# A two-layer graph network kernel: gate projections split around the transposes, the gather and decay stage reordered, a new tail

## The chip, the cores and the metric

One core of a Trainium2 chip runs the whole kernel in one launch. The metric is the device time of that core in microseconds (us), median of three runs.

## What is computed

256 nodes with 512 features go through two layers. The change lies in the last part, a delta-rule memory with four experts, of which each token uses two. Cut to it:

```python
scores = softmax(h @ Wgate); rw, sel = top_k(scores, 2); rw /= sum(rw)
q, k = l2norm(silu(h @ Wq)), l2norm(silu(h @ Wk)); v = silu(h @ Wv)      # 8 heads of 64
beta = sigmoid(h @ Wb); g = -exp(A_log) * softplus(h @ Wa + dt_bias)
...
core = einsum('ble,eblhv->blhv', w_full, o)          # o: the scan over tokens
core = core * rsqrt(mean(core * core) + 1e-05) * o_norm_weight * silu(h @ Wg)
return core.reshape(Bs, Ls, VDIM) @ Wo
```

The result is added to x, and x is the output.

## The kernel before, in words

Every engine has an order written out by hand. `build` holds five program blocks: `sync` (SP, all transfers), `gpsimd` (POOL), `tensor` (PE), `scalar` (ACT) and `vector` (DVE). They meet by counting semaphores `S[name]`; an engine that waits holds everything behind it. `link` and `signal` on DVE also make the engine wait for its own instruction.

Tokens are two chunks of 128 (`NC` = 2), features four chunks of 128 (`FC` = 4). Each token goes to its two experts, which gives 512 pairs in four chunks (`PC` = 4). A float32 product over one feature chunk with 512 columns is issued as two matmul instructions, so a projection of one token chunk (`proj_chunk`, L480) is eight.

The stages that the change and the prediction touch:

- **Gate stage** (L678 to L712). Two token chunks of the sum of two projections go to banks 2 and 3 (L681, L684). DVE adds them to x and normalises (L1523, `norm`; POOL takes the root with its power at L313). `turn` (L460) transposes the normalised chunk on PE and waits until ACT has copied it (L1056). Then the 20 small gate columns (L692) and the key projection follow. From the gate columns DVE, POOL and PE work out the experts, the places of the pairs (L702 to L708, L1573 to L1576), the decay (`vals`) and two halves of a permutation matrix (`permute`, L1564).
- **Gather and decay stage** (L713 to L799). `vals` is permuted to pairs (L757), DVE makes `pv` of it (L1599 to L1603), ACT `a4` and `a0` by an exponential (L1175, L1177). POOL fills six of the eight diagonal matrices from `pv` (L381), ACT two (`diagonals`, L1186). PE transposes a decay row per head into banks 6 and 7 in turn (`decay_row`, L724), DVE scans it (L1612), eight scans. PE gathers normalised keys as high and low part (`gathered`, L715, with `hi` of L1044 and `lo` of L1588), ACT copies them to `kp`, PE multiplies keys by keys (`pair_products`, L733), ACT copies the products (`key_products`, L1181) and POOL or DVE multiplies them with the scan (L387, five heads; L1616, three heads). When all eight are there, PE turns 32-row blocks (L797), and DVE runs a forward substitution of 31 steps (L1630 to L1636). PE's value projection (`value_half`, L748, and L813) lies around L797.
- **Scan over four pair chunks** (L974 to L1008), ending with `to_tokens(2)` and `to_tokens(3)` (L959), which add the outputs into banks 2 and 3.
- **Tail.** PE projects the second chunk of the output gate (L1011); ACT squares the sums (L1281); DVE sums per head (L1699) and adds the constant; ACT takes a square root (L1159, its table loaded at L1277, and another for the Silu at L1285); DVE multiplies by the gate (L1705), takes the reciprocal (L1710) and multiplies by it (L1711). PE turns the chunk (L1014, L1021), ACT copies it out, PE projects (L1025 and, for the second chunk, L1028 by L486), DVE adds to x (L1724) and SP writes each chunk (L233).

Of the kernel before, what the change touches and what calls it, by code (L numbers as in the profile page):

```python
# [18 lines left out]
P = 128  # L19
# [15 lines left out]
E1 = 4  # L35
# [33 lines left out]
def build(nc, d_x, d_edge, d_ew, d_w, d_rows, d_cols, d_gw, d_fw, d_out):  # L69
    with ExitStack() as ctx:  # L70
# [145 lines left out]
        def _(sp):  # L216
            sp.dma_start(edge_i[:, :, :], d_edge).then_inc(S["edges_in"], 16)
# [16 lines left out]
            sp.wait_ge(S["out"], 16 * NC)  # L234
# [9 lines left out]
        KP_BANKS = (1, 4, 3, 5, 1, 3, 6, 7)  # L244
# [9 lines left out]
        QK_BANKS = (7, 2, 1, 3, 6, 7, 2, 1)  # L254
        KT_BANKS = (2, 1, 3, 6)
# [33 lines left out]
        def _(g):  # L289
# [145 lines left out]
            for j in range(PAIR_HEADS):  # L435
                g.wait_ge(S["crow"], j + 1)
                if j % 2:
                    v = (T_b, T_c)[j // 2][:, :].rearrange("p (a c t) -> p c a t", a=2, c=PC)
                    g.tensor_copy(cend[:, :, j - 1:j + 1], v[:, :, :, P - 1]).then_inc(S["cend"], 1)
                for z in range(2):  # L440
                    g.tensor_tensor(kp[:, j, z, :], kp[:, j, z, :], crow(j), ALU.mult).then_inc(S["kqc"], 1)


        @block.tensor
        def _(pe):
# [231 lines left out]
            weight(U_O1)  # L677
            for c in range(NC):  # L678
# [9 lines left out]

            for c in range(NC):
                turn(tm(T_n), c, ("normed", 5 * NC), 3, c)  # L690
                for k in range(FC):
                    last = mm(bank[2][:, c * 20:(c + 1) * 20], fm(F_a)[:, k, c * P:(c + 1) * P],  # L692
                              gw[:, k, G_SM:G_SM + 20], start=(k == 0), stop=(k == FC - 1))
                if c == NC - 1:
                    last.then_inc(S["sm_ps"], 1)
                proj_chunk(fm(F_a), U_DK, bank[4 - c], "dk_ps", c)
# [51 lines left out]
            def value_half(ks):  # L748

                for k in ks:  # L750
                    last = mm(bank[1][:, :], fm(F_a)[:, k, 0:P], wslot(U_DV)[:, k, :], start=(k == 0), stop=(k == FC - 1))  # L751
                return last
# [20 lines left out]
            decay_row(3)  # L773
            gathered(3)
            decay_row(4)
# [4 lines left out]
            decay_row(7)  # L780
            pe.wait_ge(S["kkb"], 2)
            pair_products(2, 0, KK_BANKS, "kk_ps")
            pe.wait_ge(S["kkb"], 4)
            pair_products(3, 0, KK_BANKS, "kk_ps")
            weight(U_DV)
            pe.wait_ge(S["kkb"], POOLED)
            value_half((0, 1))
            for c in range(PC):
                last = tp(bank[2][0:HEADS, c * P:(c + 1) * P], a4[:, c, :], ident[:, :])
# [17 lines left out]
            pe.wait_ge(S["cT"], 1)  # L807
            for k in range(FC):
# [4 lines left out]
                last = mm(bank[2][:, :], fm(F_a)[:, k, P:2 * P], wslot(U_DV)[:, k, :], start=(k == 0), stop=(k == FC - 1))  # L813
# [193 lines left out]
            to_tokens(PC - 2)  # L1007
            to_tokens(PC - 1)  # L1008


            proj_chunk(fm(F_a), U_DG, bank[6], "dg_ps", 1)  # L1011
            pe.wait_ge(S["core"], 1)
            for k in range(FC):
                last = tp(bank[0][:, k * P:(k + 1) * P], tm(T_a)[:, 0, k * P:(k + 1) * P], ident[:, :])  # L1014
            last.then_inc(S["turned_ps"], 1)
            pe.wait_ge(S["turned"], NC * 4 + 1)
            for k in range(FC):
                if k == FC // 2:
# [4 lines left out]
                if k == 0:  # L1023
                    weight(U_DO)
                last = mm(bank[4][:, :], fm(F_a)[:, k, 0:P], wslot(U_DO)[:, k, :], start=(k == 0), stop=(k == FC - 1))  # L1025
            last.then_inc(S["fin_ps"], 1)
            pe.wait_ge(S["turned"], NC * 4 + 2)
            proj_chunk(fm(F_a), U_DO, bank[5], "fin_ps", 1)  # L1028
# [3 lines left out]
        def _(act):  # L1032
# [145 lines left out]
            for n in range(FC):  # L1178
                gathered(n)
# [11 lines left out]

            key_products(0)
            key_products(1)
            diagonals(6)
# [21 lines left out]
            silu(1, T_c, 0, "dv_ps").then_inc(S["silu"], 1)  # L1216
# [5 lines left out]
            silu(2, T_c, 1, "dv_ps").then_inc(S["silu"], 1)  # L1222
# [43 lines left out]
            for c in range(PC):  # L1266
# [9 lines left out]
                if c == 1:  # L1276
                    table(ACT.Sqrt, 3)  # L1277
# [4 lines left out]
            for c in range(NC):  # L1282
                root(csum[:, c * HEADS:(c + 1) * HEADS], 2 + c, 3 + c)
            act.wait_ge(S["dg_ps"], 2)
            A(tm(T_d)[:, 1, :], bank[6][:, :], ACT.Silu).then_inc(S["silu"], 1)  # L1285
            turned(0, 1, 4)
# [3 lines left out]
        def _(dve):  # L1290
# [273 lines left out]
            def permute(c):  # L1564
# [5 lines left out]
            head_sum(F_b, hmx, 0, 0)  # L1570
            dve.wait_ge(S["pos_ps"], 1)
# [8 lines left out]
            normalise(T_b, hmx, 1)  # L1580
            permute(1)
            dve.wait_ge(S["lexp"], 2)
            link(V.tensor_tensor(w, s1, sel[:, :, 0:E1], ALU.mult))
            link(V.tensor_reduce(gmx[:, 1, :], w, AX, ALU.add))
            link(V.reciprocal(gmx[:, 1, :], gmx[:, 1, :]))
            V.tensor_tensor(vals[:, :, 16:16 + E1], w, over(gmx[:, 1, :], E1), ALU.mult).then_inc(S["vals"], 1)
            dve.wait_ge(S["hi"], 1)
            V.tensor_tensor(split[:, 3, :], T_b[:, :], split[:, 2, :].bitcast(F32), ALU.subtract).then_inc(S["lo"], 1)  # L1588

# [4 lines left out]
            link(V.tensor_tensor(first[:, :, :], starts, slots, ALU.is_equal))  # L1594
            link(V.tensor_reduce(forget[:, :], first[:, :, :], AX, ALU.max))
# [8 lines left out]
                                          in1=pv[:, :, 8:16], op0=ALU.mult, op1=ALU.add), "pv", 1)  # L1604
            for h in range(HEADS):
# [17 lines left out]
            for c in range(PC):  # L1623
                ins = V.tensor_tensor_scan(cT[:, c * P:(c + 1) * P], bank[2][0:HEADS, c * P:(c + 1) * P],
                                           identz[0:HEADS, P:2 * P], 1.0, ALU.mult, ALU.add)
            ins.then_inc(S["cT"], 1)
            dve.wait_ge(S["ab_ps"], 1)
            dve.wait_ge(S["zeroed"], 1)
# [74 lines left out]
            def gated(c):  # L1703

                link(V.tensor_tensor(tm(T_a)[:, c, :], bank[2 + c][:, :], tm(T_d)[:, c, :], ALU.mult))  # L1705

            def core(c):

                dve.wait_ge(S["roots"], 2 + c)
                link(V.reciprocal(csum[:, c * HEADS:(c + 1) * HEADS], csum[:, c * HEADS:(c + 1) * HEADS]))  # L1710
                V.tensor_tensor(heads(tm(T_a)[:, c, :]), heads(tm(T_a)[:, c, :]), per_head(csum, c), ALU.mult)\  # L1711
                    .then_inc(S["core"], 1)

            head_squares(0)
            head_squares(1)
            gated(0)
            core(0)
# [50 lines left out]
```

## Time and profile before

| what | value |
|---|---|
| median of 3 runs | 313.15 us (312.38 to 313.25) |
| the profiled execution, its own time | 312.45 us |
| its span, first to last instruction | 310.7 us |
| PE, DVE, ACT, POOL busy | 94%, 63%, 36%, 23% |
| mean granted PE clock | 0.984 |

The profiled execution lies 1.75 us over its span. The page's header says how busy each engine is, its chain how the last instruction came about; the timeline and the chain of waits, asked for short stretches, give starts and durations. A wait stands in brackets behind the instruction that it held. PEclk is the granted clock as a share of full speed.

### The profile page before, as it was taken

What the parts mean: (1) busy time and instruction counts of PE and PEld (TensorE: products, weight loads), DVE (VectorE), ACT (ScalarE), POOL (GpSimd) and SP (SyncE); (2) the same over time, 40 slices, a digit from 0 to 9 for tenths busy, and PEclk for the clock granted to TensorE, in tenths of its full rate; (3) what the DMA queues carried; (4) which work ended last, traced back from release to release, by engine and by line L of the source; (5) the groups of instructions that cost most, each with busy time, mean ns of one, the idle gap of its engine ahead of it and who ended that gap; (6) DMA issues with size and microseconds to landing.
All of it is one profiled execution on the core that took longest, in us unless ns stands there. A gap on an engine that the chain in (4) does not pass through costs nothing.

```text
span 310.7 us, 5434 instructions
## 1 busy us (share of the span) xinstructions
PE 292.5 (94%) x2158; PEld 201.4 (65%) x2158; DVE 196.8 (63%) x507; ACT 112.0 (36%) x226; POOL 72.0 (23%) x111
## 2 busy tenths in 40 slices
PE   2899999999999999999999989799999999999985
PEld 2468586584765774475885455477758768989742
DVE  5586978587998878525060227959799965452271
ACT  6554375021120120212311017828359674231340
POOL 4800000100000000000000005576949994000000
PEclk9999999999999999999999999979899997999999
DMA  6999530123324040343000000000000000000001
GB/s 223 408 404 424 235 135 0 19 119 135 135 96 176 0 136 0 137 135 135 2 0 0 1 0 0 1 2 0 4 0 2 3 6 4 0 3 0 2 0 68
DMA packets 4201, 24.48 MB, mean 79 GB/s; under 512 B 848, under 2 KB 976, under 8 KB 1488
## 3 DMA queue, kind: packets, MB, share of 16 engines
q1 hardware_dynamic: 4176, 24.14, 20.6%
q8 instruction: 17, 0.28, 0.4%
q14 instruction: 8, 0.07, 0.1%
HBM read 23.61 MB, written 0.52 MB: 78 GB/s over the span
## 4 chain that ended last, share of the span: by engine, by line
PE 80%; DVE 10%; ACT 6%; issue 2%; DMA 1%; POOL 0%; SPq 0%; DVEq 0%; ACTq 0%; POOLq 0%
PE bank L486 15%; PE bank L560 7%; PE bank L500 7%; PE wide L500 4%; PE bank L939 3%; PE wide L612 2%; PE wide L486 2%; PE bank L684 2%; PE bank L654 2%; PE bank L681 2%; PE bank L955 2%; PE bank L720 2%; PE bank L751 2%; PE wide L797 1%; PE bank L527 1%
## 5 line engine op out<-in xcount | busy, mean ns | idle before, releaser
L486 PE MATMUL bank<-ring,F_a 128*128 128x512 f32 x96 | 43.4, 596 | 0.9 <-ACT F_a L1099 0.5
L313 POOL TENSOR_TENSOR rstd<-mv,mhalf 128x1 f32<-128x1 f32 x10 | 5.7, 597 | 120.1 <-DVE mv L1308 120.1
L560 PE MATMUL bank<-split 128*128 128x512 f32 x84 | 26.9, 451 | 5.8 <-ACT split L1065 5.7
L486 PEld LDWEIGHTS bank<-ring,F_a 128*128 128x128 f32 x96 | 17.9, 190 | 20.7 <-issue 18.9
L560 PEld LDWEIGHTS bank<-split 128*128 128x128 f32 x84 | 15.9, 200 | 12.0 <-DVE split L1402 6.0
L1056 ACT ACTIVATE F_a<-bank 128x512 f32<-128x512 f32 x8 | 4.8, 597 | 49.8 <-PE bank L464 47.0
L1065 ACT ACTIVATE split<-dst,ewl 128x256 fp32r<-128x256 bf16 x34 | 16.1, 503 | 3.4 <-DVE dst L1400 3.3
L560 PE MATMUL bank<-many 128*128 128x512 f32 x52 | 15.2, 427 | 0.0
L500 PE MATMUL bank<-F_b,ring 128*128 128x256 f32 x64 | 14.3, 382 | 0.0
L500 PE MATMUL wide<-F_a,ring 128*128 128x256 f32 x64 | 14.3, 379 | 0.0
L486 PE MATMUL bank<-ring,F_c 128*128 128x512 f32 x32 | 14.1, 592 | 0.0
L1400 DVE TENSOR_SCALAR dst<-iota_b,edge_f 128x256 bf16<-128x256 bf16 x34 | 9.9, 292 | 5.8 <-ACT split L1065 3.6
L500 PEld LDWEIGHTS wide<-F_a,ring 128*128 128x128 f32 x64 | 12.2, 190 | 2.1 <-issue 0.5
L500 PEld LDWEIGHTS bank<-F_b,ring 128*128 128x128 f32 x64 | 12.0, 190 | 2.0 <-ACT F_b L1050 0.5
L1633 DVE TENSOR_TENSOR bank<-wide,T_n 128x31 f32<-128x31 f32 (+15 forms) x31 | 10.8, 349 | 2.1 <-PE wide L797 1.1
L1402 DVE TENSOR_SCALAR split<-iota_b,edge_f 128x256 fp32r<-128x256 bf16 x34 | 11.8, 348 | 0.0
L1612 DVE TENSOR_TENSOR_SCAN ring<-bank,ring 128x512 f32<-128x512 f32 x8 | 9.8, 1224 | 3.2 <-PE bank L729 2.9
L560 PEld LDWEIGHTS bank<-many 128*128 128x128 f32 x52 | 9.4, 189 | 2.9 <-issue 1.4
L1635 DVE TENSOR_TENSOR T_n<-T_n,bank 128x31 f32<-128x31 f32 (+15 forms) x31 | 10.5, 339 | 1.1
L1415 DVE TENSOR_SCALAR many<-iota_b,edge_f,ewh 128x256 fp32r<-128x256 bf16 x26 | 10.7, 410 | 0.0
L1417 DVE TENSOR_SCALAR many<-iota_b,edge_f,ewl 128x256 fp32r<-128x256 bf16 x26 | 10.7, 410 | 0.0
L486 PEld LDWEIGHTS bank<-ring,F_c 128*128 128x128 f32 x32 | 6.1, 190 | 6.8 <-issue 6.2
(377 smaller groups left out, 643.1 us busy)
## 6 DMA issues: line engine op xcount, KB each, us to landing
ring<-in_weights SPq DMA_DIRECT2D x20, 1024.0 KB, 6.5
rows<-in_rows SPq DMA_DIRECT2D x1, 1548.0 KB, 15.2
xs<-in_x SPq DMA_DIRECT2D x1, 512.0 KB, 3.3
out<-xs SPq DMA_DIRECT2D x2, 256.0 KB, 2.0
fw<-in_fw SPq DMA_DIRECT2D x1, 256.0 KB, 14.3
gw<-in_gw SPq DMA_DIRECT2D x1, 184.0 KB, 15.2
edge_i<-in_edges SPq DMA_DIRECT2D x1, 34.0 KB, 1.8
ew<-in_edge_weights SPq DMA_DIRECT2D x1, 34.0 KB, 1.9
```

Source lines behind the costliest of these rows:

```text
L486: last = mm(b[:, :], act[:, k, c * P:(c + 1) * P], wslot(u)[:, k, :], start=(k == 0), stop=(k == FC - 1))
L500: last = mm((b0, b1)[o // 2][:, (o % 2) * N:(o % 2 + 1) * N], wslot(u)[:, k, o * P:(o + 1) * P], act[:, k, :], start=(k == 0), stop=(k == ...
L560: last = mm(bank[ADJ_BANKS[l][c]][:, :], held[:, 0, c * P:(c + 1) * P], held[:, 1:3, :].rearrange("p w n -> p (w n)"), start=(t == 0), sto ...
L939: last = mm(bank[1][:, h * DH:(h + 1) * DH], XT[:, c * HEADS + h, :], vp[:, c, h * DH:(h + 1) * DH], start=True, stop=True)
L1065: A(few[:, t % BUFS, 2, :], dst1[:, t % DST, :], ACT.Copy, scale=ewl[:, 0, t:t + 1])\
L1400: V.tensor_scalar(dst1[:, t % DST, :], iota_b[:, :], edge_f[:, 1, t:t + 1], None, ALU.is_equal)\
L1402: ins = V.tensor_scalar(few[:, t % BUFS, 0, :], iota_b[:, :], edge_f[:, 0, t:t + 1], None, ALU.is_equal)
L1415: V.tensor_scalar(held[:, 1, :], iota_b[:, :], edge_f[:, 1, t:t + 1], ewh[:, 1, t:t + 1].bitcast(F32), ALU.is_equal, ALU.mult)
L1417: V.tensor_scalar(held[:, 2, :], iota_b[:, :], edge_f[:, 1, t:t + 1], ewl[:, 1, t:t + 1], ALU.is_equal, ALU.mult).then_inc(S["oh1"], 1)
L1612: signal(V.tensor_tensor_scan(MT[:, h, :], bank[DEC_BANKS[h % 2]][:, :], MT[:, h, :], 0.0, ALU.mult, ALU.add), "scan", h + 1)
L1633: link(V.tensor_tensor(part, Ab[:, s_ + 1:B, s_:s_ + 1].to_broadcast([P, rest, w_]), Xb[:, s_:s_ + 1, 0:w_].to_broadcast([P, rest, w_]), A ...
L1635: signal(V.tensor_tensor(Xb[:, s_ + 1:B, 0:w_], Xb[:, s_ + 1:B, 0:w_], part, ALU.subtract), "xrow", s_ + 1)
```

## The change

It has four parts.

1. Gate stage: the first chunk is transposed between the two projections of the second sum, the second chunk ahead of the last step of the key projection; the small gate columns go right behind.
2. Gather and decay stage: the expert weights' four small DVE instructions come ahead of the wait for the places; the second half of the permutation comes ahead of the normalisation; `lo` goes behind `pv`; on ACT the query Silu and the exponential's table come ahead of `hi`, the query Square behind `a0`, and copies 2 and 3 behind the first key products. On PE half of the value projection and `decay_row(0)` come ahead of the gathers, the gathers are spread between the decay rows, and banks 0, 1 and 2 are exchanged to suit.
3. Tail: POOL's power takes the root and the reciprocal at once, in place of ACT's Sqrt and DVE's reciprocal; the second chunk is multiplied by the norm weight and the root first, by the gate last; one step of the gate projection runs ahead of `to_tokens(3)`; the first turned chunk is copied out in halves.
4. The second chunk's last projection, its add and its write go in halves of 256 columns: three writes for two.

Cut to its core:

```diff
-            for c in range(NC):
-                sp.wait_ge(S["fin"], c + 1)
-                sp.dma_start(d_out[:, c, :], xs[:, c, :]).then_inc(S["out"], 16)
+            for n, (c, f) in enumerate(OUT_PARTS):
+                sp.wait_ge(S["fin"], n + 1)
+                sp.dma_start(d_out[:, c, f], xs[:, c, f]).then_inc(S["out"], 16)
...
-        KP_BANKS = (1, 4, 3, 5, 1, 3, 6, 7)
+        KP_BANKS = (1, 4, 3, 5, 2, 3, 6, 7)
...
+            for c in range(NC):
+                ss = csum[:, c * HEADS:(c + 1) * HEADS]
+                g.wait_ge(S["squares"], 3 + c)
+                g.tensor_tensor(ss, ss, mhalf[:, 0:1].to_broadcast([P, HEADS]), ALU.pow).then_inc(S["roots"], 1)
...
+                if c:
+                    turn_last(0)
                 pe.wait_ge(S["aggT"], 2)
...
+            pe.wait_ge(S["turned"], NC * 3 + 1)
+            memory_gates(0)
+            weight(U_DK)
+            for k in range(FC):
+                if k == FC - 1:
+                    turn_last(1)
+                last = mm(bank[4][:, :], fm(F_a)[:, k, 0:P], wslot(U_DK)[:, k, :], start=(k == 0), stop=(k == FC - 1))
+            last.then_inc(S["dk_ps"], 1)
+            pe.wait_ge(S["turned"], NC * 3 + 2)
+            memory_gates(1).then_inc(S["sm_ps"], 1)
...
             last.then_inc(S["vals_ps"], 1)
+            weight(U_DV)
+            value_half((0, 1))
+            pe.wait_ge(S["act_step"], 4)
+            pe.wait_ge(S["a0"], 1)
+            decay_row(0)
             pe.wait_ge(S["hi"], 1)
             pe.wait_ge(S["lo"], 1)
             gathered(0)
-            pe.wait_ge(S["silu"], 2)
+            decay_row(1)
             gathered(1)
-            pe.wait_ge(S["silu"], 4)
-            pe.wait_ge(S["a0"], 1)
-            decay_row(0)
-            gathered(2)
-            decay_row(1)
             decay_row(2)
             pe.wait_ge(S["kp"], 2)
             pair_products(0, 0, KK_BANKS, "kk_ps")
             decay_row(3)
+            gathered(2)
+            decay_row(4)
             gathered(3)
-            decay_row(4)
             decay_row(5)
...
             decay_row(6)
-            decay_row(7)
             pe.wait_ge(S["kkb"], 2)
             pair_products(2, 0, KK_BANKS, "kk_ps")
+            decay_row(7)
             pe.wait_ge(S["kkb"], 4)
             pair_products(3, 0, KK_BANKS, "kk_ps")
-            weight(U_DV)
-            pe.wait_ge(S["kkb"], POOLED)
-            value_half((0, 1))
...
+            gate_second((0,))
             to_tokens(PC - 1)
-            proj_chunk(fm(F_a), U_DG, bank[6], "dg_ps", 1)
+            gate_second((1, 2, 3)).then_inc(S["dg_ps"], 1)
...
+            for half in range(2):
+                f = slice(half * N, (half + 1) * N)
+                for k in range(FC):
+                    last = mm(bank[(5, 3)[half]][:, 0:N], fm(F_a)[:, k, P:2 * P], wslot(U_DO)[:, k, f],
+                              start=(k == 0), stop=(k == FC - 1))
+                last.then_inc(S["fin_ps"], 1)
...
             silu_square(5, T_a, T_d, 0, "dq_ps", 3)
+            silu(6, T_a, 1, "dq_ps").then_inc(S["act_step"], 1)
+            table(ACT.Exp, 2)
             act.wait_ge(S["normal"], 2)
             high(2, T_b)
-            silu_square(6, T_a, T_d, 1, "dq_ps", 4)
-            table(ACT.Exp, 2)
...
             head_squares(0)
+            gated(0, tm(T_d)[:, 0, :])
+            core(0).then_inc(S["core"], 1)
             head_squares(1)
-            gated(0)
-            core(0)
+            gated(1, row(R_ON))
+            link(core(1))
             dve.wait_ge(S["silu"], 8)
-            link(V.tensor_tensor(tm(T_d)[:, 1, :], tm(T_d)[:, 1, :], row(R_ON), ALU.mult))
-            gated(1)
-            core(1)
+            V.tensor_tensor(tm(T_a)[:, 1, :], tm(T_a)[:, 1, :], tm(T_d)[:, 1, :], ALU.mult).then_inc(S["core"], 1)
```

## Rows read from the trace of the kernel before

**Rows 1.** The page: the chain that ended last, shares of the span by engine.

```profile
PE 80%; DVE 10%; ACT 6%; issue 2%; DMA 1%; POOL 0%; SPq 0%; DVEq 0%; ACTq 0%; POOLq 0%
```

**Rows 2.** Timeline, the gate projections: start us, us, instruction, count [idle before <- who ended it].

```profile
185.36 1.07 PE L692 MATMUL bank<-gw,F_a 128*128 128x20 f32 x8 [0.69 <-ACT F_a L1056]
```

**Rows 3.** Chain of waits, 197 to 202 us: start us, us, engine, tile, line.

```profile
197.12 1.28 DVE perm L1566
...
200.13 1.93 PE bank L757 x16
```

**Rows 4.** Timeline, 195 to 207 us, the instructions that the change reorders.

```profile
195.67 1.42 DVE L1561 TENSOR_TENSOR T_b<-T_b,hmx 128x512 f32<-128x512 f32 x2
...
199.67 1.28 ACT L1090 ACT_TABLE_LOAD   x1
...
203.05 0.19 DVE L1603 SCALAR_TENSOR_TENSOR pv<-forget,pv 128x32 f32<-128x32 f32 x1
...
203.32 6.08 POOL L381 TENSOR_TENSOR ring<-ident,pv 128x512 f32<-128x512 f32 x6 [4.84 <-DVE pv L1603]
...
203.54 0.32 ACT L1177 ACTIVATE a<-a,later 128x32 f32<-128x32 f32 x1
...
205.40 0.60 ACT L1164 ACTIVATE kp<-wide 128x512 f32<-128x512 f32 x1 [1.06 <-PE wide L720]
...
206.11 10.13 DVE L1612 TENSOR_TENSOR_SCAN ring<-bank,ring 128x512 f32<-128x512 f32 x8 [2.87 <-PE bank L729]
```

**Rows 5.** Chain of waits, 202 to 238 us, TensorE's groups.

```profile
203.65 1.71 PE wide L720 x4
...
206.01 0.93 PE bank L720 x4
...
206.94 0.44 PE bank L729 x4
...
216.74 1.91 PE bank L751 x4
...
219.09 2.35 PE wide L797 x115
...
223.31 3.34 PE bank L751 x4
...
236.42 1.12 PE bank L738 x16
```

**Rows 6.** Windows: stretch, busy us (count) PE, PEld, DVE, ACT, POOL, then PEclk, DMA share, GB/s.

```profile
203.60:205.30 1.70, 1.70 (x6) 1.20 (x5) 0.00 (x0) 0.74 (x2) 1.70 (x2) 0.50 0.04 10
...
252.00:256.00 4.00, 4.00 (x165) 2.77 (x164) 2.40 (x5) 2.35 (x4) 4.00 (x5) 1.00 0.03 8
```

**Rows 7.** Timeline, the forward substitution's ends and what follows it.

```profile
223.36 0.20 DVE L1633 TENSOR_TENSOR bank<-wide,T_n 128x31 f32<-128x31 f32 x1 [1.11 <-PE wide L797]
...
246.83 2.02 DVE L1636 STREAM_TRANSPOSE Xf<-T_n 128x1024 f32<-128x1024 f32 x1
...
250.16 1.25 PE L897 MATMUL bank<-Xf,ring 32*32 32x32 f32 x64
```

**Rows 8.** Chain of waits, the tail.

```profile
293.70 0.72 PE bank L964 x2
...
297.88 0.70 DVE T_a L1711
...
304.10 3.45 PE wide L486 x8
...
307.58 0.69 DVE xs L1724
```

**Rows 9.** POOL's powers by source line: count, duration ns min/median/max, first and last start.

```profile
L313 POOL TENSOR_TENSOR rstd<-mv,mhalf x10: 547/548/979, 8.7 to 180.5; 128x1 f32<-128x1 f32 x10
...
L347 POOL TENSOR_TENSOR deg<-deg,mhalf x1: 708/708/708, 55.9 to 55.9; 128x2 f32<-128x2 f32 x1
```

**Rows 10.** Windows, after the last write was issued: columns as in rows 6.

```profile
308.90:309.80 0.90, 0.00 (x0) 0.00 (x0) 0.00 (x0) 0.00 (x0) 0.00 (x0) 1.00 0.73 278
```

More of the change, by code:

```diff
@@ L677, in _, with turn_last, memory_gates @@
             weight(U_O1)
+            def turn_last(c):
+                pe.wait_ge(S["normed"], NC * 5 + c + 1)
+                for k in range(FC):
+                    last = tp(bank[c][:, k * P:(k + 1) * P], tm(T_n)[:, c, k * P:(k + 1) * P], ident[:, :])
+                last.then_inc(S["turned_ps"], 1)
+            def memory_gates(c):
+                for k in range(FC):
+                    last = mm(bank[2][:, c * 20:(c + 1) * 20], fm(F_a)[:, k, c * P:(c + 1) * P],
+                              gw[:, k, G_SM:G_SM + 20], start=(k == 0), stop=(k == FC - 1))
+                return last
             for c in range(NC):
@@ L686, in _ @@
                 last.then_inc(S["mix_ps"], 1)
[L689 to L696, printed above, removed]
+            pe.wait_ge(S["turned"], NC * 3 + 1)
+            memory_gates(0)
+            weight(U_DK)
+            for k in range(FC):
+                if k == FC - 1:
[4 more added lines that the diff above has]
+            memory_gates(1).then_inc(S["sm_ps"], 1)
+            proj_chunk(fm(F_a), U_DK, bank[3], "dk_ps", 1)
             weight(U_DQ)
@@ L750, in value_half @@
                 for k in ks:
-                    last = mm(bank[1][:, :], fm(F_a)[:, k, 0:P], wslot(U_DV)[:, k, :], start=(k == 0), stop=(k == FC - 1))
+                    last = mm(bank[2][:, :], fm(F_a)[:, k, 0:P], wslot(U_DV)[:, k, :], start=(k == 0), stop=(k == FC - 1))
                 return last
@@ L812, in _ @@
                     crow_product(1)
-                last = mm(bank[2][:, :], fm(F_a)[:, k, P:2 * P], wslot(U_DV)[:, k, :], start=(k == 0), stop=(k == FC - 1))
+                last = mm(bank[1][:, :], fm(F_a)[:, k, P:2 * P], wslot(U_DV)[:, k, :], start=(k == 0), stop=(k == FC - 1))
             last.then_inc(S["dv_ps"], 1)
@@ L1177, in _ @@
             A(a0[:, :, :], a4[:, :, :], ACT.Copy, scale=later[:, 0:1]).then_inc(S["a0"], 1)
-            for n in range(FC):
-                gathered(n)
+            act.wait_ge(S["act_step"], 4)
+            A(tm(T_d)[:, 1, :], tm(T_a)[:, 1, :], ACT.Square).then_inc(S["silu"], 1)
+            gathered(0)
+            gathered(1)
             def key_products(h):
@@ L1281, in _ @@
                 A(F_b[:, c * 512:(c + 1) * 512], bank[2 + c][:, :], ACT.Square).then_inc(S["core_sq"], 1)
-            for c in range(NC):
-                root(csum[:, c * HEADS:(c + 1) * HEADS], 2 + c, 3 + c)
+            for half in range(2):
+                act.wait_ge(S["turned_ps"], NC * 4 + half + 1)
+                A(fm(F_a)[:, 2 * half:2 * half + 2, 0:P],
+                  bank[(0, 7)[half]][:, half * N:(half + 1) * N].rearrange("p (k n) -> p k n", k=2), ACT.Copy)\
+                    .then_inc(S["turned"], 1)
             act.wait_ge(S["dg_ps"], 2)
             A(tm(T_d)[:, 1, :], bank[6][:, :], ACT.Silu).then_inc(S["silu"], 1)
-            turned(0, 1, 4)
+            act.wait_ge(S["turned_ps"], NC * 4 + 3)
+            A(fm(F_a)[:, :, P:2 * P], bank[1][:, :].rearrange("p (k n) -> p k n", k=FC), ACT.Copy)\
+                .then_inc(S["turned"], 1)
         @block.vector
@@ L1570, in _ @@
             head_sum(F_b, hmx, 0, 0)
+            dve.wait_ge(S["lexp"], 2)
+            link(V.tensor_tensor(w, s1, sel[:, :, 0:E1], ALU.mult))
+            link(V.tensor_reduce(gmx[:, 1, :], w, AX, ALU.add))
+            link(V.reciprocal(gmx[:, 1, :], gmx[:, 1, :]))
+            V.tensor_tensor(vals[:, :, 16:16 + E1], w, over(gmx[:, 1, :], E1), ALU.mult).then_inc(S["vals"], 1)
             dve.wait_ge(S["pos_ps"], 1)
```

74 lines of the change are left out of this document (39 added, 35 removed).

## The prediction

> **What bounds the kernel.** I read the page's chain first: 80% of the chain that ended last is PE [rows 1], so time is won where PE waits or where its order holds another engine up. Then the chain of waits and the timeline of the stretches that the diff touches, 175 to 224 us and 293 us to the end. Four things are to be seen.
>
> - In the gate stage PE idles behind each of the two transposed chunks: the small gate columns wait 0.69 us for ACT's copy, at both chunks [rows 2].
> - Then the bound passes to DVE: PE's vals product starts at 200.13, when the second half of the permutation (1.28 us at L1566, 0.76 at L1567) and four small instructions are done [rows 3]. PE had idled since 198.36.
> - `a0` is ready at 203.86, but the first scan starts at 206.11 [rows 4]: `decay_row(0)` stands behind two gathers of 1.6 and 1.71 us, of which the second is shown [rows 5]. Eight scans take 10.13 us, one every 1.27 [rows 4]. The key products must follow them, so the 32-row blocks start at 219.09 and take 4.3 us in two pieces, the first of 2.35 [rows 5], after which DVE's forward substitution starts at 223.36 [rows 7].
> - In the tail everything is one chain: to_tokens, Square, sums, root, product, transpose, copy, projection, add [rows 8].
>
> **Gate stage: -1.35 us.** The work of PE stays the same, the two waits of 0.69 go. Cover for chunk 0: its norm is ready at 174.93, the first transpose now stands at 175.1, behind the third of four projections, and the copy runs beside the fourth (3.4 us). Cover for chunk 1: it is normalised 3.2 us after its sum, at 182.2; the transpose stands at 182.6, its copy (0.6) ends at 183.7, while the last step of the key projection runs to 183.9. Both fit, the second by 0.2 us. So `sm_ps` and all that hangs on it come 1.35 earlier.
>
> **Vals product: -3.1 us.** The places now arrive at 190.9; the four small instructions ahead of them end at 191.2 and delay them by 0.2. `permute(0)` ends at 194.2, two small ones at 194.65, `permute(1)` at 195.95. Its first instruction took 1.28 us where `permute(0)`'s took 0.50; a memset of 0.95 us on POOL ran beside the slow one, and now that falls behind it, so I take 0.50 (bounds 0.50 and 1.28, no matter for the end). The vals product then waits for nothing but PE itself, which ends the second query projection at 197.0: 197.0 against 200.13. Its 1.93 us give 198.95, and `pv`, ready at 203.24 before [rows 4], comes at 200.1.
>
> **ACT, and a rule against it.** ACT now does the query Silu (197.05 to 197.65) and the exponential's table ahead of `hi`. The load took 1.28 us and the next function came out 0.2 later, 1.5 together [rows 4]: 199.15. `hi` (1.06) ends at 200.2, `a0` (two small ones) at 200.85; `lo` (DVE, 1.22) now waits behind `pv` and ends at 201.5. The row has the duration, so the sum goes by it; a switch that costs more is rival 3. The Trainium skill, ScalarE: Activation LUTs, "What ACT_TABLE_LOAD costs", puts a switch of table at 2.66 us, load and drain together, which is 1.2 more than the row shows and would make the sum 309.8.
>
> **Scans: -4.5 at their start, -3.6 at their end.** PE fills 198.95 to 200.65 with two steps of the value projection, waits for `a0` and gives decay row 0 at 201.5; POOL's first diagonal matrix is there at 201.1 (6.08 us for six), or at the latest 1 us after `lo` lets it run, 202.5. The first scan starts at 201.6 against 206.11. But the gathers now stand between the rows. By 0.93 us for a gather at full clock and 0.44 for a decay row [rows 5], 0.60 for ACT's copy [rows 4] and 1.1 for a group of key products (a later one took 1.12 [rows 5]), PE gives rows 1 to 7 at 202.9, 204.3, 206.1, 207.5, 208.9, 210.65 and 212.2. Row 3 waits for gather 1, its copy and the first key products; rows 6 and 7 stand behind such products too. So the last scan runs 212.25 to 213.5, DVE's three multiplications (1.88 in all) end at 215.4 and POOL's last at 214.6. The blocks start at 215.45 against 219.05: **-3.6**. A POOL held up by `lo` costs 0.1 here, since row 3 sets the fourth scan.
>
> What the value projection leaves after the blocks is the same: two steps and the second chunk. The first piece ran at half clock and took 3.34 us where its equal took 1.91 [rows 5]. PE was idle or on 32-row blocks ahead of it then and is so now (1.7 us idle, 4.3 of blocks), so I leave 3.34 as it is, with -1.5 and +0.3 as ends. Behind it PE's path and DVE's substitution (223.36 to 248.85) run side by side and meet at 250.16 [rows 7], both 3.6 earlier; POOL and ACT between them hang on the same events. DVE's path had 1.3 us to spare, so a faster PE could bring up to 1.3 more, not more.
>
> **Tail: -0.6 us.** The gate step ahead of `to_tokens(3)` takes 0.86 where PE idled 0.67 for DVE: to_tokens starts 0.2 late. Square, sum and constant then end at 296.2 (295.97 before). DVE multiplies by the gate beside POOL's power. The power's price is the open one. The rows have it for one column, 0.548 us, and for two, 0.708 [rows 9], none for eight. Below, it cannot cost less than two columns, 0.71; above, eight times one column, 4.38. I take the line through the two points, 0.16 a column: **1.67 us**. Then the root is there at 297.9, the product that read 297.88 to 298.57 [rows 8] ends at 298.6, and only now, DVE being in order, do the sums of chunk 1 start (0.92): 299.55, power to 301.25, product, product with the gate: 302.7, against 301.44 before. PE starts the first projection 0.4 earlier, thanks to the half copies, and waits at its last step for this chunk. Transpose 0.44, that step 0.86, then the second projection, 3.45 in all as before [rows 8], to 307.5; the last add is of 256 columns, about 0.42 for 0.69. The last add ends at 308.0 against 308.27: -0.3. The last write is half as large; the burst of the old one is 0.9 us at a share of 0.73, 0.66 us full [rows 10], so half saves 0.3, at least nothing. The third write's issue (0.34) lies beside PE's last half.
>
> **Sum:** -3.6 - 0.3 - 0.3 = -4.2; the 1.35 and 3.1 above are stages on the way to 3.6. The profiled execution took 312.45: 308.25. It lay 0.7 under the median and 0.07 over the fastest; adding half of that, I forecast **308.6**.
>
> **Rivals.**
>
> 1. The clock falls in the gathers anyway. The granted clock is 0.50 (1.2 GHz) from 202.3 to 205.7, as [rows 6] show in their first row; before it PE had idled 1.8 us and then run narrow products only. Now it has full projections up to 197.0 and again from 198.95, and a stretch of small products with one gate step every 2 us kept 1.00 [rows 6]. If it falls all the same, gathers take 1.7 again: rows 1, 2 and 3 come at 203.85, 205.75 and 207.55, the last scan ends at 215.0, the blocks start at 216.95. +1.5: **310.1**. The Trainium skill, TensorE: Matmul & The Clock Gate, Part 1, has the clock follow how busy the array was lately. By that rule the idle time that goes (1.8 us) speaks for the forecast, and the trace agrees, the clock having fallen behind it.
> 2. The power is cheap, 0.71 us. Then the second chunk is ready at 300.8, before PE wants it at 301.2, and the whole tail gains 2.2 instead of 0.6: **307.0**. For it: the step to the second column may be start-up. Against: it is 29% for one column.
> 3. The table switch, now with `hi` and `pv`'s exponential right behind it, holds ACT for as long again as its load, 1.28 us: the first decay row and all behind it are late by that: **309.9**. Against: in the row the next function stood 0.2 us behind the load. The skill's figure, above, is this case.
> 4. Slower: the power costs by the column in full, 4.38. It is twice in the chain, since the second power can't start until DVE, in order behind `core(0)`, has summed chunk 1. 2 x 2.71 over the forecast is 314.0, and with one of them held up as the longest of ten was (0.98 for 0.55 [rows 9]) **314.4**. It turns the gain into a loss against 313.15 from a power of 3.95 us. Against it: two columns cost 0.71, not 1.1.
> 5. Nothing happens: scans hide behind PE, and the rest is absorbed where the two paths meet. Against: both paths start from the blocks.
>
> **How the numbers follow.** Forecast 0.45, rival 1 0.20, rival 2 0.15, rival 3 0.08, rival 4 0.06, rival 5 0.06. The range goes from 306.4 (rival 2 with some of the faster value step) to 311.2 (rivals 1 and 3 together, nearly). A measurement here can tell 0.3%, 0.94 us. Faster: forecast, rivals 1, 2 and 3, 0.88, less 0.01 for several mishaps at once: 0.87; same 0.07; slower 0.06.
>
> **What would show it.** Right: L692's products without a wait; vals product starting where the query projection ends; first scan about 4.5 us earlier, blocks 3.6; the clock at 1.00 in the first gathers; POOL's 128x8 power near 1.7 us, and PE waiting about 0.6 us for the second chunk ahead of the last step of the first final projection. Wrong: scans that wait for POOL's matrices or for a late `a0`; a power far from 1.7; the substitution earlier but t32 (L897) not.

## The result, and the profile after

The changed kernel took 309.1 us (median of six runs, 307.24 to 309.6) against 312.76 for the kernel before on the same chip: 0.9868 of it, interval 0.983 to 0.9906. The forecast was 308.6. The profiled execution took 309.23 with a span of 307.5 and a mean granted clock of 0.983; before it was 312.45, 310.7 and 0.984, so 3.22 went where 4.2 was forecast. The chain is still PE's, as in [rows 1]:

```profile
PE 82%; DVE 8%; ACT 4%; issue 2%; POOL 1%; DMA 1%; POOLq 1%; SPq 0%; DVEq 0%; ACTq 0%
```

From the gate stage to the first scan, in the timeline of the changed kernel (start us, us, instruction; a wait in brackets). These lines answer to [rows 2 to 4]:

```profile
178.30 0.96 PE L694 MATMUL bank<-gw,F_a 128*128 128x20 f32 x8
...
183.09 1.06 PE L694 MATMUL bank<-gw,F_a 128*128 128x20 f32 x8
...
184.18 0.20 ACT L1170 ACTIVATE sm<-bank 128x40 f32<-128x40 f32 x1 [1.16 <-PE bank L694]
...
192.47 3.60 PE L492 MATMUL bank<-ring,F_a 128*128 128x512 f32 x8
...
195.90 1.86 PE L781 MATMUL bank<-vals,perm 128*128 128x20 f32 x16
...
196.72 1.28 ACT L1126 ACT_TABLE_LOAD   x1
...
198.12 1.04 ACT L1080 ACTIVATE split<-T_b 128x1024 fp32r<-128x1024 f32 x1
...
199.02 7.07 POOL L382 TENSOR_TENSOR ring<-ident,pv 128x512 f32<-128x512 f32 x6 [3.63 <-DVE pv L1643]
...
199.26 1.89 DVE L1646 TENSOR_TENSOR split<-T_b,split 128x1024 fp32r<-128x1024 f32 x1 [0.33 <-ACT split L1080]
...
201.07 1.21 DVE L1654 TENSOR_TENSOR_SCAN ring<-bank,ring 128x512 f32<-128x512 f32 x1
```

Neither group of gate columns (L694) waits any more. The vals product (L781) starts in the instant in which the query projection (L492) ends. But `lo` took 1.89 us, with POOL's diagonal matrices beside it, and the first scan stands right behind it. The rest of the scans, DVE alone in the same timeline:

```profile
202.98 2.58 DVE L1654 TENSOR_TENSOR_SCAN ring<-bank,ring 128x512 f32<-128x512 f32 x2 [0.70 <-PE bank L753]
206.33 3.94 DVE L1654 TENSOR_TENSOR_SCAN ring<-bank,ring 128x512 f32<-128x512 f32 x3 [0.77 <-PE bank L753]
211.04 1.22 DVE L1654 TENSOR_TENSOR_SCAN ring<-bank,ring 128x512 f32<-128x512 f32 x1 [0.77 <-PE bank L753]
212.71 1.23 DVE L1654 TENSOR_TENSOR_SCAN ring<-bank,ring 128x512 f32<-128x512 f32 x1 [0.45 <-PE bank L753]
```

Each bracket is a wait for PE's next decay row, where [rows 4] had eight scans without one. What PE did meanwhile, in the chain of waits, answers to [rows 5]:

```profile
201.29 1.16 PE bank L744 x4
202.45 0.44 PE bank L753 x4
202.89 0.94 PE wide L744 x4
...
205.66 0.58 PE bank L753 x4
...
212.04 0.59 PE bank L753 x4
```

Gathers (L744) and decay rows (L753) take what they took at full clock before, but the first gather, ahead of which PE had waited for `lo`, takes 1.16, and a row behind the narrow key products 0.58, as one such row did in the kernel before. The blocks then start at 216.00 (219.02 before, 215.45 forecast), and the granted clock falls behind them (windows; columns are the busy time of each engine with its instructions, then PEclk and DMA):

```profile
214.00:216.00 2.00, 0.24 (x4) 0.03 (x1) 1.89 (x4) 1.13 (x2) 1.94 (x3) 1.00 0.00 0
216.00:218.00 2.00, 2.00 (x106) 2.00 (x108) 1.97 (x2) 0.00 (x0) 2.00 (x2) 0.58 0.00 0
218.00:220.00 2.00, 2.00 (x100) 1.94 (x94) 1.32 (x5) 0.63 (x1) 1.94 (x3) 0.50 0.03 8
220.00:222.00 2.00, 2.00 (x3) 0.97 (x4) 1.76 (x8) 0.63 (x1) 1.81 (x4) 0.50 0.00 0
222.00:224.00 2.00, 2.00 (x4) 0.74 (x4) 1.79 (x7) 0.90 (x2) 1.04 (x1) 0.71 0.00 0
```

PE was busy for 0.24 of the 2 us ahead of the fall to 0.50 (1.2 GHz). In the gathers, where [rows 6] had 0.50, it is 1.00 now. The kernel before has a fall here too, but only at the end of its blocks, and PE was busy for at least 1.83 of each 2 us from 214 to 222 (the same columns, kernel before):

```profile
218.00:220.00 2.00, 2.00 (x57) 1.33 (x58) 1.22 (x2) 0.62 (x2) 1.94 (x3) 1.00 0.03 8
220.00:222.00 2.00, 1.83 (x96) 1.78 (x92) 1.97 (x5) 0.00 (x0) 2.00 (x2) 1.00 0.00 0
...
224.00:226.00 2.00, 2.00 (x4) 0.71 (x3) 1.76 (x8) 0.00 (x0) 1.81 (x4) 0.50 0.00 0
```

So the changed kernel lost the half clock in its gathers and got it in its blocks, which take 3.89 us there and took 4.3 in two pieces before.

The tail, in the chain of waits (start us, us, engine, tile, line), answers to [rows 8]:

```profile
291.68 0.61 ACT F_b L1319
...
293.28 1.68 POOL csum L447
...
296.59 1.70 POOLq L70
...
298.38 0.70 DVE T_a L1753
...
299.86 0.66 PE bank L1054 x4
300.52 0.86 PE wide L1056 x2
301.38 1.82 PE wide L1062 x8
303.20 1.74 PE bank L1062 x8
...
304.96 0.42 DVE xs L1768
```

Both powers (L447, the second as POOL's queue time) are in the chain. The 3.22 us, stage by stage; each length is a difference of two starts in one trace, so the shift of an earlier stage drops out:

| stretch | before | after | difference | forecast |
|---|---|---|---|---|
| start to second-sum product (untouched) | 168.22 | 167.61 | -0.61 | 0 |
| from there to `sm` copied | 18.25 | 16.57 | -1.68 | -1.35 |
| `sm` to the 32-row blocks | 32.55 | 31.82 | -0.73 | -2.25 |
| blocks to the tail's first Square | 75.42 | 75.68 | +0.26 | +0.2 |
| first Square to the end of the last add | 13.83 | 13.70 | -0.13 | -0.5 |
| last add to the end of the execution | 4.18 | 3.85 | -0.33 | -0.3 |

The executions of one kernel differ in their mean granted clock, which comes in steps of about 0.0055, and the time steps with it. So small effects are compared at equal mean clock (mean us, in brackets the executions; 0.984 counts as 0.983, 0.987 and 0.988 as 0.989). Equal mean clock doesn't say that the falls came at the same place, and the rows pool executions on several chips. Executions in the slow state (a mean clock of 0.95 or less, one of the changed kernel at 0.653 with 424.88 us) and those at 0.978 are not in the table.

| kernel | 1.00 | 0.994 | 0.989 | 0.983 |
|---|---|---|---|---|
| before | 308.83 (2) | 309.88 (6) | 311.28 (12) | 312.59 (23) |
| after | | 307.37 (2) | | 309.33 (4) |
| after, again | | 307.96 (2) | 308.86 (3) | 309.86 (5) |
| gate stage alone | | 308.89 (3) | 309.05 (3) | 310.68 (3) |
| middle alone | | 309.38 (2) | 310.87 (5) | 311.76 (5) |
| all but the tail | | 308.35 (2) | 308.98 (2) | 310.50 (8) |

### The profile page after: what moved, and what is told of

Same layout as the page of the kernel before. It is cut to its first block, busy times and chain, and to the rows that moved or that the text cites. A ratio compares the mean times of both kernels' runs of the same rounds, so it can differ in the third digit from the quotient of the medians.

```text
span 307.5 us, 5448 instructions
## 1 busy us (share of the span) xinstructions
PE 289.8 (94%) x2166; PEld 200.6 (65%) x2166; DVE 196.5 (64%) x506; ACT 109.0 (35%) x222; POOL 75.6 (25%) x113
## 4 chain that ended last, share of the span: by engine, by line
PE 82%; DVE 8%; ACT 4%; issue 2%; POOL 1%; DMA 1%; POOLq 1%; SPq 0%; DVEq 0%; ACTq 0%
PE bank L492 16%; PE bank L566 7%; PE bank L506 7%; PE wide L506 4%; PE bank L962 3%; PE wide L618 2%; PE bank L706 2%; PE bank L660 2%; PE bank L701 2%; PE bank L978 2%; PE bank L744 2%; PE bank L762 1%; PE bank L908 1%; PE wide L819 1%; PE bank L533 1%
## 5 line engine op out<-in xcount | busy, mean ns | idle before, releaser
L492 PE MATMUL bank<-ring,F_a 128*128 128x512 f32 x88 | 39.8, 596 | 1.1 <-ACT F_a L1135 0.6
L492 PEld LDWEIGHTS bank<-ring,F_a 128*128 128x128 f32 x88 | 16.4, 190 | 19.3 <-issue 17.6
L1092 ACT ACTIVATE F_a<-bank 128x512 f32<-128x512 f32 x6 | 3.6, 598 | 45.3 <-PE bank L470 28.3
L492 PE MATMUL bank<-ring,F_c 128*128 128x512 f32 x32 | 14.1, 592 | 0.0
L447 POOL TENSOR_TENSOR csum<-csum,mhalf 128x8 f32<-128x8 f32 x2 | 3.3, 1665 | 38.2 <-DVE csum L1743 38.2
```

The lines of the kernel that those rows point to most:

```text
L492: last = mm(b[:, :], act[:, k, c * P:(c + 1) * P], wslot(u)[:, k, :], start=(k == 0), stop=(k == FC - 1))
```

## The experiments

**The gate stage alone.** The kernel before with the split projections of the gate stage only:

```diff
+                if c:
+                    turn_last(0)
...
-                turn(tm(T_n), c, ("normed", 5 * NC), 3, c)
...
+            pe.wait_ge(S["turned"], NC * 3 + 1)
+            memory_gates(0)
...
+                if k == FC - 1:
+                    turn_last(1)
```

> The kernel before with the gate stage of the change alone (transposes inside the projections, small gate columns right behind). Theory A (each part gives what its waits cost): the two waits of 0.69 us go and everything behind hangs on the gate columns, so 1.4 us less than before, ratio 0.9955, and the L692 products without a wait. Rival B (the stage behind, bound by DVE's permutation, absorbs it): less than 0.4 us, ratio 0.999 to 1.000, with the vals product at the same distance from the first projection as before.

Measured: 0.9961 (0.9916 to 1.0006), which by itself is no more than a hint; at equal clock 1.0, 2.2 and 1.9 us less than before, and 1.2, 1.8 and 1.7 less than the kernel before on the same chip. The gate stage is worth what the forecast gave it, 1.35. Its timeline brought something else, the old order of the middle in an execution in which the clock stayed at 1.00 in the gathers:

```profile
198.23 1.93 PE L775 MATMUL bank<-vals,perm 128*128 128x20 f32 x16 [1.77 <-DVE vals L1604]
...
202.82 10.13 DVE L1630 TENSOR_TENSOR_SCAN ring<-bank,ring 128x512 f32<-128x512 f32 x8 [1.48 <-PE bank L747]
...
215.73 2.42 PE L815 MATMUL wide<-ident,ring 32*32 32x32 f32 x115
```

and the second gather, in its chain of waits:

```profile
201.19 0.94 PE wide L738 x4
```

with the clock, in the columns of the windows above:

```profile
200.00:206.00 6.00, 5.99 (x44) 4.57 (x44) 3.94 (x8) 2.12 (x5) 4.58 (x5) 1.00 0.00 0
```

The gather takes 0.94 here and not 1.71 [rows 5], and the eight scans run without a gap. PE had waited for `vals` as long as in the kernel before, 1.77 us, and the clock did not fall behind that wait. From `sm` (184.58) to the blocks it is 31.15 us: 0.67 less than in the new order, 1.4 less than in the profile before, and all of the 1.4 lies ahead of the first scan.

**The middle alone**, the second part of the change without the other three:

> The kernel before with the gather and decay stage of the change alone (order of DVE, ACT and PE from the places of the pairs to the 32-row blocks, and the banks). Theory A (the changed profile: the vals product 1.9 us earlier, but lo held up by POOL and decay rows slow behind narrow products): 1.3 us less than before at equal clock, 311.1 us; with lo at 1.9 us. Rival B (the prediction's price of this part): 2.25 us less, 310.1. Rival C (it only shifts the wait to where the two paths meet): under 0.5 us less.

Its core, of the hunks listed in the change:

```diff
+            value_half((0, 1))
...
+            decay_row(0)
             pe.wait_ge(S["hi"], 1)
             pe.wait_ge(S["lo"], 1)
             gathered(0)
+            decay_row(1)
```

Measured: 0.9947 (0.9916 to 0.9977), at equal clock 0.4 to 0.8 us less, 0.6 to 1.1 against the kernel before on the same chip. From `sm` to the blocks 31.82, as in the whole change. So the middle brings 0.4 to 1.1 us and not 2.25.

**All but the tail**, the changed kernel with the old tail, output in two parts again:

```diff
-            gate_second((0,))
             to_tokens(PC - 1)
-            gate_second((1, 2, 3)).then_inc(S["dg_ps"], 1)
+            proj_chunk(fm(F_a), U_DG, bank[6], "dg_ps", 1)
```

> The changed kernel with its whole tail (root, order of products, halves, output) put back as before. Theory A (by the profiles the new tail saves 0.15 us up to the last add and 0.3 us in the last write): 0.45 us slower than the changed kernel, about 309.5 us, 0.9893 of before. Rival B (the halves save more, 1 us or over, and the profile hides it): 310 us or more. Rival C (the new tail gives nothing): 309.1.

Measured: 0.9923 (0.9891 to 0.9956); at clocks of 0.994 and 0.983 it takes 0.4 to 1.2 us more than the changed kernel (on other chips), at 0.989 only 0.1, against 0.6 forecast for the tail. Against the gate stage alone, on the same chip, it is 0.1 to 0.5 less, a second measure of how little the middle brings.

**No edit**, the changed kernel once more, beside its variants:

> The changed kernel once more, unedited, as the measure of the three runs beside it on the same chip. Both theories (the stages' gains add up; the clock's falls spread the executions): 309 us in the median, ratio 0.987 to 0.990, executions between 307.2 and 309.7 that order by their mean clock, 0.994 near 307.4 and 0.983 near 309.4.

Measured: 309.54 against 312.59, 0.992 (0.9884 to 0.9955). Its median differs by 0.44 from the first one's, and at equal clock by 0.5 to 0.6. Nothing smaller than that is read from times below. At equal clock it is 1.8, 2.7 and 2.7 us under the kernel before on the same chip (0.994, 0.989, 0.983).

**POOL after `lo`.** POOL waits for `lo` ahead of its first diagonal matrix:

```diff
             g.wait_ge(S["pv"], 1)
+            g.wait_ge(S["lo"], 1)
```

> The changed kernel, in which POOL waits for lo before it fills the diagonal matrices. Theory A (lo takes 1.89 us instead of 1.22 because POOL's product of two SBUF operands runs beside it, and the gathers wait for lo): lo back at 1.22 us, first gather 0.65 us earlier, first scan 0.5 us later, but the fourth scan, which PE's order sets, 0.5 earlier: 0.4 to 0.6 us less than the changed kernel at equal clock. Rival B (lo is slow because of its own operands or ACT): lo stays at 1.9 and the time rises by 0 to 0.5 us. Rival C (POOL's matrices become the bound): lo is short and the time the same or longer.

Measured: 307.68, 0.9845 (0.9808 to 0.9882); at a clock of 0.989 307.97 (5 executions) for 308.86 of the changed kernel again, on another chip. Its timeline:

```profile
199.39 1.23 DVE L1647 TENSOR_TENSOR split<-T_b,split 128x1024 fp32r<-128x1024 f32 x1 [0.32 <-ACT split L1081]
...
201.92 3.74 DVE L1655 TENSOR_TENSOR_SCAN ring<-bank,ring 128x512 f32<-128x512 f32 x3 [1.30 <-POOL ring L383]
```

`lo` is back at 1.23, the six matrices at 6.08. The first scan starts 0.7 later behind the vals product, but the first gather comes earlier, and from the vals product to the blocks it is 19.51 for 20.10. Here the two steps, side by side, slowed each other by more than the one that waits now loses.

**Sums first.** DVE sums both chunks ahead of the first product with the gate:

```diff
             head_squares(0)
+            head_squares(1)
             gated(0, tm(T_d)[:, 0, :])
             core(0).then_inc(S["core"], 1)
-            head_squares(1)
```

> The changed kernel with one line moved: DVE sums chunk 1 ahead of the first product by the root, so that POOL can start its second power right behind the first (294.96 instead of 296.63 in the changed kernel's profile). Theory A (the second chunk is late because the second power, 1.68 us, starts 1.67 us late): the second chunk ready about 1.7 us earlier, of which only PE's idle time ahead of the last step, 0.45 us, counts: 308.65 us, and PE has no wait there. Rival B (the second chunk is not what PE waits for): no change.

Measured: 308.78, 0.9876 (0.9827 to 0.9926). The time alone shows nothing, but the tail's timeline does:

```profile
292.25 3.30 POOL L447 TENSOR_TENSOR csum<-csum,mhalf 128x8 f32<-128x8 f32 x2 [34.80 <-DVE csum L1743]
...
298.43 0.60 PE L1054 MATMUL bank<-ident,T_a 128*128 128x128 f32 x4
```

The two powers run back to back and PE no longer waits for the second chunk. From the first Square to the end of the last add it is 13.24 us for 13.70: 0.46 less. The second power stood in the chain because DVE summed chunk 1 late, as the prediction had it.

**ACT's root in the new tail.** The order of the new tail, but Sqrt on ACT and the reciprocal on DVE:

```diff
-                g.tensor_tensor(ss, ss, mhalf[:, 0:1].to_broadcast([P, HEADS]), ALU.pow).then_inc(S["roots"], 1)
...
+            root(csum[:, 0:HEADS], 2, 3)
...
+            root(csum[:, HEADS:2 * HEADS], 3, 4)
...
+                link(V.reciprocal(csum[:, c * HEADS:(c + 1) * HEADS], csum[:, c * HEADS:(c + 1) * HEADS]))
```

> The changed kernel with the root by ACT's Sqrt (table loaded in the scan stage) and DVE's reciprocal, as before, in place of POOL's power; all else of the new tail stays. Theory A (the power, 1.68 us against 0.21 + 0.23, is the tail's main cost, and the table load that it saves is off the path): first product by the root 0.85 us earlier, second chunk about 1 us earlier, 308.1 us, 1.0 less than the changed kernel. Rival B (the Silu's table load, 1.28 us, now lies between the second root and the gate, and makes the second chunk late by as much as the power did): within 0.3 us of the changed kernel or slower.

Measured: 307.81, 0.9849 (0.9797 to 0.99), at equal clock 0.1 to 1.3 us under the changed kernel. Its chain of waits:

```profile
290.78 0.61 ACT F_b L1316
...
293.30 0.70 DVE T_a L1753
...
295.29 1.28 ACT L1325
296.57 0.01 issue
296.58 0.61 ACT T_d L1325
```

The first chunk is multiplied by its root 2.52 us after the Square began; with the power it was 3.38. In all 12.77 for 13.70: 0.93 less. The next bound is seen too: the load of the Silu's table (L1325), which the power had made unnecessary behind a root. Of the 1.6 us that rival 2 gave to a cheap power, this leaves 0.93.

**Whole output.** The second chunk's last projection, add and write in one piece again, everything else as changed:

```diff
-            OUT_PARTS = ((0, slice(0, D)), (1, slice(0, N)), (1, slice(N, D)))
+            OUT_PARTS = ((0, slice(0, D)), (1, slice(0, D)))
...
+            proj_chunk(fm(F_a), U_DO, bank[5], "fin_ps", 1)
```

> The changed kernel with the second chunk's last projection, add and write whole again (512 columns, two writes in all). Theory A (the halves save 0.27 us in the last add and 0.3 us in the last write): 0.6 us slower than the run of the changed kernel beside it at equal clock, about 309.7 us; last add 0.69 us, span behind it 2.45 us. Rival B (the saved time is in the last add only, a write costs the same whatever its size): 0.3 us slower, 2.1 us behind the last add.

Measured: 310.03, 0.9949 (0.9899 to 0.9999); at equal clock 0.1 to 0.9 us more than the kernel without this edit. The profile says 0.6: the last add takes 0.69 for 0.42, and from its end to the end of the span 2.47 pass for 2.12. The halves are worth what they were forecast.

**Fill.** Eight zero bf16 products go ahead of the blocks, where PE waits for DVE anyway. They add nothing to any result:

```diff
+            pe.wait_ge(S["kkb"], POOLED)
+            keep_clock(1, 8)
```

> The changed kernel with eight products of a zero tile (128x512 bf16, into bank 1, which is free) on PE between the transposes of a4 and the 32-row blocks, where PE idles 1.7 to 3 us waiting for the last scan and DVE. They add work that the kernel does not need. Theory A (the half clock behind the blocks follows from PE's idle time and the blocks together): the granted clock stays up in the first value product behind the blocks in most executions, that product takes 1.7 to 1.9 us instead of 3.56, and the median falls by 0.7 to 1.5 us, mean clock 0.989 or 0.994 instead of 0.983. Rival B (the blocks alone are enough): the clock falls as before, no change. Rival C (the zero products reach past the wait and delay the blocks): slower by up to 0.3 us.

Measured: 307.9, 0.9848 (0.9807 to 0.9889). The same windows as above, and the products in the timeline:

```profile
214.00:216.00 2.00, 1.95 (x11) 0.87 (x9) 1.97 (x4) 1.30 (x2) 1.94 (x3) 1.00 0.00 0
...
220.00:222.00 2.00, 2.00 (x7) 1.01 (x6) 1.69 (x8) 0.78 (x2) 1.81 (x4) 1.00 0.00 0
222.00:224.00 2.00, 1.75 (x5) 0.48 (x3) 1.82 (x6) 0.75 (x2) 1.19 (x1) 1.00 0.00 0
```

```profile
214.45 1.67 PE L549 MATMUL bank<-zer 128*128 128x512 bf16 x7
...
219.96 1.98 PE L775 MATMUL bank<-ring,F_a 128*128 128x512 f32 x4
```

In this execution the clock stays at 1.00, and the value products behind the blocks take 1.98 where they took 3.56. The blocks begin at 216.16, as long behind `sm` as without the products (31.82), t32, the first products behind DVE's substitution (L897 of before), at 245.77 for 247.14. That is 1.37 less, close to the 1.3 up to which the prediction let a faster PE go before DVE's substitution binds. But the profile is one of two executions at 1.00; three were at 0.994, one at 0.989. The changed kernel had none of 16 at 1.00 and nine at 0.983, so falls are fewer with the products; POOL after `lo`, without them, had none at 0.983 either. At 0.994 the time, 308.13, is not under the changed kernel's 307.37 and 307.96.

**More fill**, two such products in the blocks at two places besides:

```diff
+                if t in (10, 20):
+                    keep_clock(1, 2)
```

> As the run before, with two more zero products after a third and after two thirds of the blocks (they delay DVE's substitution by 0.9 us, which had 1.3 us to spare against PE's path). Theory A (low activity of PE alone makes the clock fall): the fall behind the blocks is gone in all executions, the value product takes 1.8 us; PE's path gains 1.7 less 0.9 and DVE's loses 0.9, so between 0.3 us slower and 0.8 us faster than the run before. Rival B: clock as before and 0.9 us slower than the run before.

Measured: 307.32, 0.9855 (0.9807 to 0.9904). Five of six executions are at 1.00, within 307.14 to 307.64, the sixth at 0.989 (311.3). The price is on the path here: the last add ends at 303.35 for 302.28. Steadier, hardly quicker: from the blocks to t32 it is 30.81 us, where the fill ahead of them alone had 29.61 and the changed kernel 31.14.

**The best parts together.** First ACT's root, POOL after `lo` and the fill ahead of the blocks (no further edit):

> Three edits on the changed kernel together: ACT's root and DVE's reciprocal in the new tail, POOL's matrices behind lo, eight zero products ahead of the blocks. Theory A (they act in different stages and add up: 0.9, 0.6 and, where the clock stays up, 1.5 to 2): 306.2 us in the median, 3 us under the changed kernel, spread 304.5 to 308. Rival B (the meeting point of PE's path and DVE's substitution absorbs what the earlier blocks bring): 307.

Measured: 307.24, 0.9852 (0.9791 to 0.9912), 306.32 at 0.994 and 307.86 at 0.989, with one execution of 311.16 at 1.00, which the clock doesn't explain. It is the 307 of rival B, not the 306.2 of the sum. Its profile shows why the fill can't be called enough. PE was as busy ahead of the blocks as in the fill's profile, and the clock fell behind them all the same:

```profile
214.00:216.00 2.00, 1.93 (x10) 0.79 (x9) 1.89 (x4) 1.15 (x2) 1.94 (x3) 1.00 0.00 0
...
220.00:222.00 2.00, 2.00 (x3) 0.96 (x4) 1.76 (x8) 0.64 (x2) 1.81 (x4) 0.50 0.00 0
```

Then with the products inside the blocks as well:

> As best_fill, with the two pairs of zero products inside the blocks as well. Theory A (the clock then stays up behind the blocks in nearly every execution, at a fixed price of 0.8 us): 305.8 us in the median, executions within 0.6 us of each other but for one in six. Rival B (the price outweighs what the steady clock gives): 306.5 us or more, slower than best_fill in the median.

Measured: 305.71, all six between 305.53 and 306.0, all at a clock of 0.999 or 1.00; 0.9812 (0.9758 to 0.9866). It is 3.8 us under the changed kernel beside it and 6.9 under the kernel before. The page's row of the granted clock, in 40 slices, says why:

```profile
PEclk9999999999999999999999999999999999999999
```

where the changed kernel has a 5 in the slice from 215 us and a 7 in that from 254. Against the profile of the three edits alone, the stretch from the blocks to t32 is hardly shorter, 30.82 us for 30.98; the stretch from t32 to the tail's first Square is, 42.60 for 44.28. That profile has a second fall there, 0.50 in 258:260, and this one has none.

## Why the prediction came out as it did

**Gate stage: right.** No wait ahead of L694's products, 1.68 against 1.35 us. The 0.33 more is that these products, now behind others, add 0.80 and 0.90 us to the chain for 1.07 each, less 0.11 for the transposes.

**Vals product and ACT: right.** It starts as the query projection ends. The load of the exponential's table took 1.28 us, began 0.02 behind the query Silu and was followed by `hi` at 198.12, 0.12 behind it. The Trainium skill, ScalarE: Activation LUTs, "What ACT_TABLE_LOAD costs", adds a drain and comes to 2.66; here no such time stands before or behind the load, and the row was the better term. Rival 3, that the load holds ACT again, is out by the same rows.

**Scans: right in mechanism, the term mis-sized.** "-3.6" for the blocks held 2.25 for this stage; it gave 0.73. From `sm` (forecast at 185.1) to PE's decay row 1 the forecast had 17.8 us, measured were 18.7 (202.89 less 184.18): `lo` ran 1.89 for 1.22, beside a POOL to which the prediction had charged only 0.1, and the first gather took 1.16 for 0.93. Rows 3, 6 and 7, behind narrow products, took 0.58 for 0.44 each; the trace before had such a row too, but the prediction took the 0.44. That is 0.67 + 0.23 + 0.42 = 1.3 of the 1.5 that are missing, and PE, not DVE, sets the pace. The deeper error is the base. The 2.25 were counted against an execution whose gathers ran at half clock, as though that belonged to the old order; the gate stage alone shows the old order without it and 0.67 quicker than the new. Of the 0.73 that this stage gave in the profile, nothing is left against the old order at full clock; what the new order bought there is at most that the fall came elsewhere.

**The clock: half right.** Rival 1 did not come in the gathers. But the mean clock of the profile is as before, 0.983 for 0.984: the half clock now covers the blocks and the four steps behind them, which had 3.34 us in [rows 5], were left "as it is" and took 3.56. The reason that the prediction gave, that the fall in the gathers followed PE's idle time of 1.8 us, is not borne out: the gate stage alone has an idle time of 1.77 at the same place and no fall behind it. The Trainium skill, TensorE: Matmul & The Clock Gate, Part 1, ties the clock to how busy the array was. The traces agree in part: 0.24 us busy in 2 went ahead of the fall in the changed kernel and 1.95 ahead of none with the fill, but 1.83 or more of each 2 us in the kernel before, and 1.93 with the three edits together, went ahead of a fall too. What decides it in a single execution stays open.

**Tail: right in most terms.** The power of eight columns took 1.68 and 1.65 us, forecast 1.67. Two columns' price (rival 2) and eight times one column's (rival 4) are both out. PE waited for the second chunk as said; freed of that wait, the tail was 0.46 shorter, where 0.6 of waiting was forecast. The gate step ahead of to_tokens showed no cost of its own, for which the prediction had 0.2; the write gave 0.33. First Square to last add gave 0.13 less, where the parts of the forecast come to 0.5. The second chunk was ready 8.12 us behind the Square, forecast 8.06; most of the 0.37 is behind it: the transpose took 0.66 us of the chain for 0.44, PE having waited for it, and the halves of the projection 1.82 and 1.74 for 3.45 together.

**The sum.** 4.2 forecast, 3.22 found, of which 0.61 lies ahead of the change and is no merit of it. Rival 5 (nothing happens) is out. So the forecast was met in part by luck: the middle gave 1.5 and the tail 0.4 too little, the untouched start 0.6 and the gate stage 0.3 more.

**Left open.** The old middle with the new gate stage, tail and fills was not tried; by the 31.15 us it might be quicker still. From `sm` to t32 the profile of the gate stage alone, without a fall, has 61.77 us, the changed kernel 62.96 with one and the fill 61.43 without. That the middle's 0.4 to 1.1 us at equal clock come from falls that cost less behind the blocks, where DVE's path hides part of them, is argued, not shown.

## What to carry to other kernels

Before an order of instructions is credited with a saving, look whether the stretch it is measured against ran at the granted clock that the new one is assumed to have; here that was 1.4 of the forecast 2.25 us. Idle PE time ahead of narrow products is worth a trial with zero products where PE waits anyway: they did not delay the blocks and brought 1.37 us in one profile, but in another the clock fell all the same. Only with a few more on the path did executions become alike, 11 of 12 at 0.999 or 1.00. A function moved to a slower engine must be priced each time that it is needed: the power saved a table load of 1.28 us that stood in the chain, and two powers in the chain still cost 0.93 us against ACT's root.

## What the runs showed of the hardware

- Executions of one kernel fall into steps of the mean granted clock, 0.0055 each, and the kernel before lay at 308.83 us with none, 309.88, 311.28, 312.59 and (at 0.978) 314.05 with more: 1.1 to 1.5 us a step.
- A DVE subtraction of two SBUF operands took 1.89 us beside POOL's products and 1.23 without them; POOL's own took 7.07 for six matrices instead of 6.08, and the whole of it fell on one of the six, 2.03 us where the others took 1.05. The Trainium skill, GPSIMD Engine Reference, "Key points", has the two engines share their SBUF interfaces when DVE has two SBUF inputs, and the trace agrees. The scans, with one operand in PSUM, showed nothing of the kind.
- POOL's power takes 0.548, 0.708 and 1.67 us for one, two and eight columns: a line of 0.16 a column.
- What a fall costs depends on its place. From t32 to the tail's first Square, profiles with a fall between 256 and 262 us took 44.3 to 44.6 us (kernel before, changed, gate stage alone, middle alone, old tail, the three edits together), the seven others, at 1.00 there, 42.6 to 43.3. From the blocks to t32 it was 30.6 to 31.7 us with a fall and 30.62 (gate stage alone) and 29.61 (fill) without.
